# Reordering the first loads and adding a third result buffer in the last sequence of an attention and expert-FFN layer

### What does this kernel compute?

```python
x = layernorm(x + attention(x))       # x: 32 x 2048 x 1024, float32
x = layernorm(x + ffn(x))

# attention: 8 heads of 128, one shared k and v head, causal, sinusoidal position added to q and k
q = x @ Wq + bq + pe; k, v = split(x @ Wkv + bkv); k = k + pe
out = softmax(mask(q @ k.T / sqrt(128))) @ v @ Wo

# ffn: groups of 32 tokens; 32 experts x 4 sets, one token of a group chosen for each
logits = einsum('bntd,des->bntes', grouped, Wc) + bc + tie
perm = (logits == max(logits, axis=-3))
permuted = einsum('bntd,bntes->bnesd', grouped, perm)
inner = relu(einsum('bnesd,esdf->bnesf', permuted, W1) + b1)     # f = 32
result = einsum('bnesf,esdf->bnesd', inner, W2) + b2
out = einsum('bnesd,bntes->bntd', result, perm)
```

### What does the change do?

Start: the small constants go through GpSimd's queue instead of SyncE's. SyncE issues x, pe, and the four quarters of wq without them in between. xT of block 1 waits until the second quarter of wq is staged, and xT of block 2 until the last quarter of wo is. The first x tiles, wc and b2 are issued behind wo. Middle: for every xT load from block 4 on, the landing time that the ordering of units assumes is 10 us later. End: in the last batch the second layer goes round three result buffers instead of two; three buffers of w2 move to make room.

```diff
     w2e = [at(f"w2e{i}", [128, 2048], BF16, off) for i, off in enumerate(
         [WQ + i * 4 * KB for i in range(5)] + [XT, XT + 4 * KB, QT, QT + 4 * KB]
-        + [WO + i * 4 * KB for i in range(4)] + [KT, VS, PR])]
+        + [WO + i * 4 * KB for i in range(4)] + [QT + (8 + 4 * i) * KB for i in range(3)])]
+    assert QT + 28 * KB <= AT
+    rpn.append(at("rpn2", [128, 4096], BF16, QT + 20 * KB))
...
-    def load_xT(n):
+    def load_xT(n, after=()):
...
         xT_tok[n] = [P.dma("gpsimd", xbuf(n).rearrange("p (c t) -> p c t", c=CH), src,
-                           f"d_xT{n}" if n < 3 else "d_xT", [qkv_done[0 if n == 3 else n - 1]] if n > 2 else (),
+                           f"d_xT{n}" if n < 3 else "d_xT", [qkv_done[0 if n == 3 else n - 1]] if n > 2 else after,
                            size=2097152)]
+        if n > 3:
+            P.when[xT_tok[n][0]] += 10.0
...
-        if i == 0:
-            staged["kv"] = P.dma("scalar", st_kv, dwkv, "c_kv", size=1048576)
+    staged["kv"] = P.dma("scalar", st_kv, dwkv, "c_kv", size=1048576)
+    load_pe(0)
+    for dst, src, key in [(bk, dbk, "bk"), (bvb, dbvb, "bvb"), (bq, dbq, "bq"), (ident, dident, "ident"),
+                          (tri, dtri, "tri"), (bc, dbc, "bc"), (b1, db1, "b1"), (tie, dtie, "tie")]:
+        load(dst, src, key, "gpsimd")
     for i in range(4):
         staged[f"q{i}"] = P.dma("sync", st_q[:, i * 2048: i * 2048 + 2048].rearrange("p (c t) -> p c t", c=8),
...
-        if i == 0:
-            load_pe(0)
-            load_pe(1)
-            for dst, src, key in [(bq, dbq, "bq"), (bk, dbk, "bk"), (bvb, dbvb, "bvb"), (bc, dbc, "bc"), (b1, db1, "b1"),
-                                  (tie, dtie, "tie"), (ident, dident, "ident"), (tri, dtri, "tri")]:
-                load(dst, src, key)
-    load_xT(1)
+    load_pe(1)
+    load_xT(1, [staged["q1"]])
...
-    load_xT(2)
-    staged["c"] = P.dma("sync", st_c, dwc, "c_c")
-    staged["b"] = P.dma("sync", st_b, db2, "c_b")
...
     def load_wo():
...
+        for t4 in range(4):
+            load_x(0, t4)
+        staged["c"] = P.dma("sync", st_c, dwc, "c_c")
+        staged["b"] = P.dma("sync", st_b, db2, "c_b")
+        load_xT(2, [staged["o3"]])
...
+    def rpn_place(s, rr):
+        return rr % ring_of(s)
+
+    def ring_of(s):
+        return 2 if s < LAST else 3
+
+    def all_stored(s):
+        return [rps_tok[(s, rr)] for rr in (13, 14, 15)]
...
-        dst = rpn[rr % 2][:, at0: at0 + 512]
-        free[b] = copy_out(dst, ps, [w1_done[s], rpn_free[rr % 2], t], 0.62, 0.72)
+        k = rpn_place(s, rr)
+        dst = rpn[k][:, at0: at0 + 512]
+        free[b] = copy_out(dst, ps, [w1_done[s], rpn_free[k], t], 0.62, 0.72)
...
-                    for tt in range(4 if s < LAST else 10):
-                        when_reached([rps_tok[(s, 14)], rps_tok[(s, 15)], rpe_free[tt]], lambda tt=tt: load_rpe(s, tt))
+                    for tt in range(4 if s < LAST else 10):
+                        when_reached(all_stored(s) + [rpe_free[tt]], lambda tt=tt: load_rpe(s, tt))
...
-            second = [(lambda q=q: (s, q // 2) in w2_tok and (q < 4 or (s, q // 2 - 2) in rps_tok),
+            second = [(lambda q=q: (s, q // 2) in w2_tok and (q // 2 < ring_of(s) or (s, q // 2 - ring_of(s)) in rps_tok),
...
     casts = [(0.4 + 3.2 * i / 32, i) for i in range(32)]
-    for t4 in range(4):
-        load_x(0, t4)
     unit_k(0)
```

More of the change, by code:

```diff
@@ L682, in build_nc @@
     w2_tok, w2_free = {}, [None, None]
-    rpn_free, rpe_free = [None, None], [None] * 10
+    rpn_free, rpe_free = [None] * 3, [None] * 10
     x2f_free = [None] * 4
@@ L836, in store @@
                                     [[2048, 128], [4 * 65536, 2], [1, 2048]]),
-                    rpn[rr % 2].rearrange("p (a d) -> p a d", a=2),
-                    f"d_rps{rr % 2}", scat_done.get(s - 1, []) + evs, size=1048576)
-                rpn_free[rr % 2] = rps_tok[(s, rr)]
+                    rpn[k].rearrange("p (a d) -> p a d", a=2),
+                    f"d_rps{k}", scat_done.get(s - 1, []) + evs, size=1048576)
+                rpn_free[k] = rps_tok[(s, rr)]
                 if rr == 15:
                     for tt in range(4 if s < LAST else 10):
-                        when_reached([rps_tok[(s, 14)], rps_tok[(s, 15)], rpe_free[tt]], lambda tt=tt: load_rpe(s, tt))
+                        when_reached(all_stored(s) + [rpe_free[tt]], lambda tt=tt: load_rpe(s, tt))
             when_reached(evs, store)
@@ L856, in load_rpe @@
         rpe_tok[(s, tt)] = P.dma("sync", rpl[i].rearrange("p (j d) -> p j d", j=2), src, f"d_rpe{i}",
-                                 [rps_tok[(s, 14)], rps_tok[(s, 15)], rpe_free[i]] + u_free[s], size=1048576)
+                                 all_stored(s) + [rpe_free[i]] + u_free[s], size=1048576)
     def load_x2f(s, tt):
```

### What does the profiler show before the change?

One profiled execution on the slowest core, in us unless ns is written; L12 is line 12 of the kernel. 1 busy time (PEld: TensorE's weight loads), 2 busy tenths in 40 slices (PEclk: granted clock), 3 DMA queues, 4 the chain that ended last, 5 costly groups with the idle time before them and its releaser, 6 DMA issues.

```text
span 1869.2 us, 39338 instructions; the slowest of 8 cores (1832.9 to 1869.2 us)
## 1 busy us (share of the span) xinstructions
PE 1591.0 (85%) x16832; PEld 906.8 (49%) x16832; DVE 1117.6 (60%) x2261; ACT 979.7 (52%) x1404; POOL 520.8 (28%) x898
## 2 busy tenths in 40 slices
PE   3899999999989999789988989889997999685634
PEld 1455656565645555355544645455553645253200
DVE  1566443677555567776654566786654565765745
ACT  1445657366757545255764726256674837154500
POOL 0143140303102154601303062620303044710046
PEclk8999999958999999957999999975999999855855
DMA  9998771525557698743637598843647499857797
GB/s 207 230 162 143 131 170 28 164 93 164 192 163 234 197 306 266 251 147 98 225 135 235 178 280 290 263 170 115 192 158 227 167 289 331 274 203 271 294 279 282
DMA packets 112623, 383.35 MB, mean 205 GB/s; under 512 B 9792, under 2 KB 29376, under 8 KB 107456
## 3 DMA queue, kind: packets, MB, share of 16 engines
q1 hardware_dynamic: 76032, 282.26, 46.5%
q0 software_dynamic: 36272, 97.53, 21.0%
q10 hardware_dynamic: 144, 1.05, 0.2%
HBM read 281.19 MB, written 148.90 MB: 230 GB/s over the span
## 4 chain that ended last, share of the span: by engine, by line
PE 64%; DMA 15%; DVE 9%; ACT 4%; issue 3%; SPq 2%; POOL 2%; POOLq 0%; DVEq 0%; ACTq 0%
PE X L510 12%; PE X L585 10%; PE S L482 10%; PE X L407 9%; PE X L707 7%; DMA rp_scratch<-rpn 5%; PE S L736 4%; PE X L818 3%; DMA rpe<-rp_scratch 3%; DMA xTb<-xT 3%; SPq L95 2%; DVE pTn L529 2%; DMA rpl<-rp_scratch 2%; ACT pr L489 2%; PE X L432 2%
## 5 line engine op out<-in xcount | busy, mean ns | idle before, releaser
L489 ACT ACTIVATE pr<-S 128x1024 bf16<-128x1024 f32 (+2 forms) x640 | 564.0, 901 | 327.2 <-PE S L482 321.6
L510 PE MATMUL X<-vS,pr 128*128 128x129 bf16 x4352 | 363.2, 220 | 23.3 <-DVE pTn L529 22.7
L510 PEld LDWEIGHTS X<-vS,pr 128*128 128x128 bf16 x4352 | 285.9, 98 | 143.5 <-DVE pTn L529 51.8
L482 PE MATMUL S<-qT,kT 128*128 128x512 bf16 (+3 forms) x1280 | 342.2, 349 | 3.8 <-DVE e1tmp L762 1.8
L585 PE MATMUL X<-w_o,atT 128*128 128x512 bf16 x992 | 237.2, 386 | 11.4 <-ACT rpn L394 8.6
L394 ACT CAST rpn<-X 128x512 bf16<-128x512 f32 x280 | 162.0, 589 | 153.1 <-PE X L818 114.3
L407 PE MATMUL X<-xTb,w_q 128*128 128x512 bf16 x864 | 206.7, 386 | 8.9 <-ACT w_q L319 3.6
L726 ACT CAST gq<-X 128x512 bf16<-128x512 f32 x256 | 148.4, 586 | 121.3 <-PE X L707 100.0
L726 DVE CAST gq<-X 128x512 bf16<-128x512 f32 x256 | 173.5, 690 | 60.6 <-PE X L707 39.9
L707 PE MATMUL X<-pmt,x2b 32*128 32x128 bf16 x2048 | 158.6, 300 | 17.3 <-DVE gq L726 5.7
L414 DVE SCALAR_TENSOR_TENSOR qT<-X,bq_s,pe_s 128x512 bf16<-128x512 f32 x116 | 86.9, 749 | 135.6 <-PE X L407 135.6
(11 more groups left out here) (119 smaller groups left out, 1934.7 us busy)
## 6 DMA issues: line engine op xcount, KB each, us to landing
rp_scratch<-rpn SPq DMA_DIRECT2D x64, 1024.0 KB, 5.9
rpe<-rp_scratch SPq DMA_DIRECT2D x56, 1024.0 KB, 13.6
xw<-x SPq DMA_DIRECT2D x64, 512.0 KB, 5.5
w1s<-cw SPq DMA_DIRECT2D x32, 1024.0 KB, 5.7
x_scratch<-xw POOLq DMA_DIRECT2D x60, 512.0 KB, 6.2
x2f<-x_scratch SPq DMA_DIRECT2D x52, 512.0 KB, 6.8
y<-x2f POOLq DMA_DIRECT2D x52, 512.0 KB, 8.9
w2s<-cw SPq DMA_DIRECT2D x48, 512.0 KB, 4.9
```

Of the source, the lines that this page charges most:

```text
L482: t = P.pe(lambda e, kc=kc, q0=q0, col=col, w=w, slot=slot: e.matmul(S[sl][:, col: col + w], kT[slot][:, (kc % 4) * 128: (kc % 4) * 128 + ...
L489: ex = P.act(lambda e: e.activation(out=pr[pl][:, 0: width], in_=S[sl][:, 0: width], func=AF.Exp, bias=-CSHIFT, scale=SCALE), [pr_free[pl] ...
L510: t = P.pe(lambda e, kc=kc, q0=q0, col=col, sub=sub, c0=c0, slot=slot: e.matmul(PV[sub // 2][:, c0: c0 + 129], pr[pl][:, col + sub * 128 - ...
```

### How fast was the old version?

| | |
|---|---|
| time, median of 3 (lowest to highest) | 1876.25 us (1870.59 to 1880.45) |
| profiled execution, its own time | 1870.73 us |
| span of its slowest core, and of all | 1869.2 us (1832.9 to 1869.2) |
| PE busy | 1591.0 us, 85% |
| DVE, ACT, POOL busy | 60%, 52%, 28% |
| DMA rate in the first two of 40 slices (0 to 93 us) | 207 and 230 GB/s, busy share 0.9 in tenths |
| DMA in slice 38 (1729 to 1776 us) | 294 GB/s, busy share 0.7 in tenths |
| chain that ended last | PE 64%, DMA 15%, DVE 9%, ACT 4% |

### What was expected?

It took TensorE to set the time across the three touched stages, so their gains should mostly reach the end: 8 + 7 + 5 = 20 us from 1876.25 gives 1856 us, range 1840 to 1872, faster 0.83.

### Faster or slower?

The edit saved 1.3% of the run time.

| | before | after |
|---|---|---|
| median | 1873.6 us (1870.59 to 1880.45, 4 runs) | 1851.52 us (1847.65 to 1988.9, 4 runs) |
| ratio to before, 95% interval | | 0.987 (0.9827 to 0.9913) |
| profiled execution, its span on the slowest core | 1870.73, 1869.2 us | 1847.65, 1846.1 us |
| median span of the 8 cores | 1855.8 us | 1830.3 us |

A forecast was written before the change was run, and what follows sets the result against it.

The forecast's parts named there:

- the start: First loads: the last quarter of w_q lands 12 us earlier, so scores can run steadily sooner; counted as 8 us.
- the end: Last batch's second layer: three result buffers overlap casts with stores; fourteen results would save 10 us, counted as 7 us.
- the middle: TensorE's 13.1 us of waits for xTb in two places: later assumed landing reorders its stream; may only move waits, 5 us.
- Its sum: Start: about 7.7 MB ahead of the last quarter at 207 to 230 GB/s, given as 35 to 38 us.
- transfers that stay saturated: After the start: xT1, wo and x come later than before relative to the matmuls; 8 us counted from 12 us earlier.
- The forecast of 2.7 us for one: Last batch's second layer: transfer time per result with three buffers, from transfers 0.7 busy at 294 GB/s.
- The reloads behind them: After the last second layer's stores: the 41 us of reloads stay, only earlier.
- The feared other side: Held-back xT1 and xT2 arrive late, the shifted order starves attention in every block: 1888 us; slower was given 0.05.

### Why was the prediction right, and where its terms were not?

The kernel took 1851.5 us instead of 1873.6; the prediction said 1856, 20 us faster, in a range that holds the result. It had counted 8 us for the start, 7 for the end and 5 for the middle. The runs give about 0, 7 and 11. The end was right; the start was 8 us too high and the middle 6 too low, and that these two errors cancelled is luck.

**The main cause of the gain is the later assumed landing time of xT**, one line that adds 10 us to an estimate and moves no transfer by itself. Alone it took the kernel to 0.9942 of before (10.9 us, interval 6.6 to 15.2), and taken out of the whole change it cost 11.4 us. The estimate orders TensorE's stream. Before, the k projections of blocks 9 and 13 stood ahead of output projections and scatter units that were ready, and TensorE waited 12.4 us for xT (mean of the 8 cores); with the line alone it waited 1.3 us. The prediction gave this term 5 us, because it feared that the waits would only move. That was the step that failed: TensorE's waits showed 13.1 us in two places, and what has to be asked is whether TensorE has ready work to put ahead of them. It had: 6.3 us of output projections, scatter units and attention stood directly behind the one of block 9, and the same units behind that of block 13, against waits of 6.2 us in the mean.

**The start was counted at 8 us and gave none that the time shows.** The prediction reasoned that SyncE's queue sat on small constants and that without them the last quarter of wq would be there 12 us earlier. That held and was even modest: the quarter was cast at 34.80 us instead of 55.38, and the first scores came 17 us earlier (median of the cores). (Its sum was a little off: 7.7 MB at 207 to 230 GB/s are 33 to 37 us and not 35 to 38; the changed kernel moved 260 to 270 GB/s there.) But the next thing TensorE needs is xT of block 1. It was released at 25 us into transfers that wo, the first x tiles, wc and b2 shared, took 34.6 us and landed at 59.6 on the slowest core, so block 1's k projection began at 59.7 us against 59.4 (medians of the cores). The start alone left the time where it was (1.0019 of before, 0.999 to 1.0048), and leaving it out of the whole change changed nothing (0.9909 against 0.9906). The prediction named the mechanism, transfers that stay saturated and xT of block 1 later relative to the matmuls, and took 4 us off for it; it should have followed the path to the next block's input and taken off all 12.

That sharing, and not the transfer itself, made it late: with wo and what follows it held until xT of block 1 had landed, the same load took 15.9 us, and block 1's k projection began at 49.9 us. The Trainium skill, page "DMA: Bandwidth & Descriptors", section "Queues, rings and completion order", says that each DMA engine takes turns between the queues it has work for, packet by packet; by that rule a load on GpSimd's queue gets slower when SyncE's queue is full, and the trace agrees (34.6 us beside wo, 15.9 us without it). Yet in the profiled execution of that kernel only 3 of those 10 us were left at the end. A new wait for xT of block 4 took 2.4 of them; what took the rest was not isolated, and the measured times do not decide how much stayed.

**The end was counted at 7 us, and that is about what it gave.** From the first matmul of the last second layer to the end of the program the kernels with two result buffers took 158.2 to 160.0 us and those with three 149.8 to 153.7 (medians of the cores), in the mean 7.0 us less; the pair that differs in the third buffer alone shows 4.5 (158.2 against 153.7). The time of the third buffer alone, 0.9986 with an interval of 0.9952 to 1.0021, shows no gain by itself; together with the new start it was 0.9967 (0.9942 to 0.9993), 6 us. The mechanism was as foretold: casts overlap stores, and a result costs 3.0 us instead of 3.45. The forecast of 2.7 us for one was a little low, since it took the busy transfers at their rate from before; overlapping stores moved 339 GB/s while the transfers were busy, instead of 388. The reloads behind them took about as long as before, as foretold (82.9 us against 81.5 in the mean, scatter included).

**The feared other side** was that the held-back xT of blocks 1 and 2 starves later blocks, and that the kernel takes 1888 us. The first half happened at block 1 alone, where the 8 cores waited 6 to 17 us, and it only ate the start's own gain.

### What carries over to other kernels?

When loads are put in a better order, follow the chain to the next block's input, not just to the first matmul: an earlier start is worth only what the next needed transfer allows, and what shares the transfers with it sets when it lands. Where an engine's stream is ordered by estimates, look for waits that have ready work directly behind them in the stream; a pessimistic estimate for that one load can be worth the whole wait, and such waits, summed on each core and averaged over the cores, were a good forecast of the gain here (11.1 us fewer, 10.9 gained). When a stage gets more buffers, read the transfers' busy share first: from 0.73 there was a little to win, and at 0.95 a further buffer would have almost nothing to fill.

### What did the runs show of the hardware?

- The issue of one small load held SyncE's queue for 14.39 us while large loads were under way; eight small constants behind it took 0.9 to 4.4 us each. On GpSimd's queue the same eight constants took 0.54 to 0.69 us each. SyncE's queue stayed slow for large loads in the changed kernel too (18.89 us for the four quarters of wq).
- A long wait cost more than its length. After TensorE had stood still for 8 us the next eight 128x512 matmuls took 3.56 us instead of 1.89. The same shows behind 15 of the 16 waits for xT of the kernel before (these 15 were 4.1 to 9.2 us long; 3.1 to 3.6 us for the eight), while behind the four waits of 1.0 to 1.5 us that the changed kernel kept they took 1.9 us. The granted clock in the 4 us after the 8 us wait was 0.56, near the lower of its two levels (1.2 of 2.4 GHz):

```profile
760.00:764.00 4.00, 3.92 (x17) 1.70 (x18) 0.32 (x1) 0.00 (x0) 0.59 (x1) 0.56 1.00 323
```

- The DRAM-to-DRAM casts of the FFN weights kept the transfers busy at a low rate. In a stretch of the kernel before in which they made up 98% of the transfers' time:

```profile
84.00:104.00 20.00, 16.57 (x120) 8.93 (x119) 13.99 (x28) 9.23 (x11) 6.43 (x7) 1.00 0.99 113
```

  113 GB/s at a busy share of 0.99, where the stores of the changed kernel's last stage moved 322 GB/s at 0.95.
